# Order of the DMA queue, of the last output projections and of the first normalisations in a conditioned attention kernel

## The diff under test

The queue issues the reads of the probabilities directly behind their put, ahead of the store, and the put is in two parts, heads 0 and 1 first. From sequence 24 on the output projections leave the loop and stand between the pieces of the last two tiles. Sequences 25 to 27 are normalised earlier, and their modulation moves in part from ScalarE to VectorE (`HELD` = 24). At the start the first four normalisations come ahead of the copy of the vectors.

```diff
+        last_probs = [z[:, h, :] for h in range(HPT)]
-        h_banks = [score[0], score[1], score[2], score[3]]
-        o_banks = [bank_a, bank_t, bank_y, bank_b]
+        HELD = SEQS - 2 * GB
+        o_banks = dict(zip(range(HELD, SEQS), (bank_a, bank_b, bank_y, bank_a, bank_b, bank_y, bank_t, bank_a)))
+        def hpart(n):
+            return n % 2 if n < HELD else n % 4
...
             def put_probs(s):
-                sp.wait_ge(probs_blocked, MOVED * (s + 1))
                 if s > 0:
                     sp.wait_ge(p_moved, 64 * s)
-                sp.dma_start(p_dram[:, :], p_blocks[:, :]).then_inc(p_put, 16)
+                for first, end in ((0, 2), (2, MOVED)):
+                    sp.wait_ge(probs_blocked, MOVED * s + end)
+                    sp.dma_start(p_dram[...][:, :, first:end, :], p_blocks[...][:, :, first:end, :]).then_inc(p_put, 16)
             def move_probs(s):
...
-                sp.wait_ge(p_put, 16 * (s + 1))
+                sp.wait_ge(p_put, 32 * (s + 1))
...
-            for s in range(SEQS + 3):
-                if within(s - 1) and s - 1 < LAST:
-                    move_probs(s - 1)
-                if 0 <= s - 5 < SEQS - GB:
+            for s in range(LAST - 1):
+                if 0 <= s - 5:
                     move_z2(s - 5)
...
-                if s < LAST:
-                    put_probs(s)
+                put_probs(s)
+                move_probs(s)
                 if s - 6 >= 0:
                     store(s - 6)
...
+            move_z2(LAST - 6)
+            load_res(LAST - 4)
+            put_z2(LAST - 5)
+            move_z2(LAST - 5)
+            put_probs(LAST - 1)
+            move_probs(LAST - 1)
+            for n in range(HELD, SEQS - GB):
+                store(n)
+                load_res(n + GB)
...
# TensorE, start
-            nc.tensor.transpose(bank_t[:, 0:64], vec_rows[:, :], ident[0:64, 0:64]).then_inc(vec_turned, 1)
-            pe.wait_ge(vec_kept, 1)
+            nc.tensor.transpose(score[1][:, 0:64], vec_rows[:, :], ident[0:64, 0:64]).then_inc(vec_turned, 1)
...
# TensorE, after the loop (the loop now ends with s = 30, and projects out only sequences below HELD)
+            scores(LAST)
+            pe.wait_ge(pair_kept, LAST - 1)
+            turn_probs(LAST - 1, 3)
+            turn_z2(HELD + 3, bank_b)
+            project_out(HELD, o_banks[HELD])
+            turn_last_probs(0)
+            pe.wait_ge(u_done, HELD + 4)
+            project_out(HELD + 1, o_banks[HELD + 1], 0, 6)
+            pe.wait_ge(y_done, LAST - 1)
+            weigh(LAST - 1)
+            turn_last_probs(1)
+            turn_last_probs(2)
+            turn_last_probs(3)
+            turn_y(LAST - 1)
+            project_out(HELD + 1, o_banks[HELD + 1], 6, 3)
+            weigh(LAST)
+            project_out(HELD + 1, o_banks[HELD + 1], 9, 3)
+            pe.wait_ge(y_done, LAST)
+            project_out(HELD + 2, o_banks[HELD + 2], 0, 4)
+            turn_y(LAST)
+            project_out(HELD + 2, o_banks[HELD + 2], 4, 8)
+            pe.wait_ge(out_added, HELD + 1)
+            project_out(HELD + 3, o_banks[HELD + 3], 0, 6)
+            turn_z2(SEQS - GB, score[0])
+            project_out(HELD + 3, o_banks[HELD + 3], 6, 6)
+            for i in range(1, GB):
+                turn_z2(SEQS - GB + i, score[i])
             for n in range(SEQS - GB, SEQS):
-                turn_z2(n, h_banks[n % GB])
-            project_out(SEQS - 5, bank_b)
-            for n in range(SEQS - GB, SEQS):
...
+                project_out(n, o_banks[n])
...
# VectorE, start
             stats_z(0, GB)
+            for m in range(GB):
+                normalise_z(m)
             ve.wait_ge(vec_turned, 1)
-            V.tensor_copy(vec_cols[:, :], bank_t[:, 0:64]).then_inc(vec_kept, 1)
+            V.tensor_copy(vec_cols[:, :], score[1][:, 0:64]).then_inc(vec_kept, 1)
...
-            for m in range(GB):
-                normalise_z(m)
...
# VectorE, loop: step 29 normalises 26 and 27 as well; step 30 blocks z2 of 26 ahead of the
# probabilities and modulates 25
+                if s == LAST - 1:
+                    block_z2(s - 4)
+                block_probs(s, 0)
...
+                block_probs(s, 1)
+                if s == LAST - 1:
+                    modulate_moved(s - 5)
+                block_probs(s, 2)
...
+                if s == LAST - 2:
+                    normalise_y(s - 3)
+                    normalise_y(s - 2)
# VectorE, after the loop
+            silu(HELD + 1)
+            modulate_moved(HELD + 2)
+            for h in range(HPT):
+                maxima(LAST, h)
+            silu(HELD + 2)
+            modulate(HELD + 3, bank_b)
+            for h in range(HPT):
+                keep_last_probs(h)
+            silu(HELD + 3)
+            divide_y(LAST - 1)
+            stats_y(LAST - 1)
+            add_out(HELD, o_banks[HELD])
+            divide_y(LAST)
+            stats_y(LAST)
+            moments_y(G - 1)
+            add_out(HELD + 1, o_banks[HELD + 1])
...
```

More of the change, by code:

```diff
@@ L196, in within, with y_bank @@
             return 0 <= m < SEQS
+        def y_bank(s):
+            return bank_t if s == LAST else bank_y
         @block.sync
@@ L229, in put_probs @@
             def put_probs(s):
-                sp.wait_ge(probs_blocked, MOVED * (s + 1))
                 if s > 0:
                     sp.wait_ge(p_moved, 64 * s)
-                sp.dma_start(p_dram[:, :], p_blocks[:, :]).then_inc(p_put, 16)
+                for first, end in ((0, 2), (2, MOVED)):
+                    sp.wait_ge(probs_blocked, MOVED * s + end)
+                    sp.dma_start(p_dram[:, :].rearrange("p (c h e) -> p c h e", c=HPT, h=MOVED)[:, :, first:end, :],
+                                 p_blocks[:, :].rearrange("p (c h e) -> p c h e", c=HPT, h=MOVED)[:, :, first:end, :]).then_inc(p_put, 16)
             def move_probs(s):
@@ L308, in _ @@
                     load_mask_parts(s // KT + 1)
-                if GB <= s - 3 < SEQS:
+                if GB <= s - 3:
                     load_res(s - 3)
-                if s < LAST:
-                    put_probs(s)
+                put_probs(s)
+                move_probs(s)
                 if s - 6 >= 0:
                     store(s - 6)
-                if 0 <= s - 4 < SEQS - GB:
+                if 0 <= s - 4:
                     put_z2(s - 4)
@@ L318, in _ @@
                     put_z(s + 7)
-            for n in range(SEQS - GB + 1, SEQS):
+            move_z2(LAST - 6)
[7 more added lines that the diff above has]
+                load_res(n + GB)
+            for n in range(SEQS - GB, SEQS):
                 store(n)
@@ L360, in project_out @@
                     pe.wait_ge(h_split, n + 1)
-                hi, lo = hT_hi[part(n)], hT_lo[part(n)]
+                hi, lo = hT_hi[hpart(n)], hT_lo[hpart(n)]
                 last = products(bank[:, :], three(lambda k: hi[:, k, :], lambda k: lo[:, k, :],
@@ L410, in turn_probs, with turn_last_probs @@
                 last.then_inc(pair_turned, 1)
-            def turn_last_probs(h, bank):
+            def turn_last_probs(h):
                 pe.wait_ge(exp_done, HPT * LAST + h + 1)
@@ L415, in turn_last_probs @@
                     cols = slice(b * P, (b + 1) * P)
-                    last = nc.tensor.transpose(bank[:, cols], probs[h][:, cols], ident[:, :])
+                    last = nc.tensor.transpose(score[h][:, cols], last_probs[h][:, cols], ident[:, :])
                 last.then_inc(probs_turned, 1)
@@ L428, in weigh @@
                 turned = p_turns[:, :].rearrange("p (a h b n) -> p h b a n", a=GB, h=MOVED, b=GB)
+                into = y_bank(s)
                 for b in range(GB):
@@ L433, in weigh @@
                         moving = turned[:, h, b, :, :] if whole is None else whole[:, cols].rearrange("p (a n) -> p a n", a=GB)
-                        last = mm(bank_y[HD * h:HD * (h + 1), cols].rearrange("p (a n) -> p a n", a=GB),
+                        last = mm(into[HD * h:HD * (h + 1), cols].rearrange("p (a n) -> p a n", a=GB),
                                   v[g % 2][:, b, t * P + HD * h:t * P + HD * (h + 1)], moving, start=True, stop=True, tile_position=(0, HD * h))
@@ L440, in turn_y @@
                 for b in range(GB):
-                    last = nc.tensor.transpose(bank_y[:, b * P:(b + 1) * P], yT[:, b * P:(b + 1) * P], ident[:, :])
+                    last = nc.tensor.transpose(y_bank(s)[:, b * P:(b + 1) * P], yT[:, b * P:(b + 1) * P], ident[:, :])
                 last.then_inc(y_turned, 1)
@@ L504, in embed_sum @@
                 last.then_inc(emb_summed, 1)
-            for s in range(SEQS + 1):
-                if within(s):
-                    scores(s)
+            for s in range(LAST):
+                scores(s)
                 if s == 0:
@@ L515, in _ @@
                     turn_z(GB, bank_t)
-                if 0 < s <= LAST:
+                if 0 < s:
                     if s == 1:
@@ L542, in _ @@
                     project("k", s + 1)
```

(137 more changed lines are left out.)

## What the kernel has to compute

```python
# x (32, 128, 512), cond (32, 1024), mask (32, 128); 16 heads of 32 columns
xn = layer_norm(x, norm_w, norm_b)
q, k = xn @ q_w + q_b, xn @ k_w + k_b
att = softmax(q k^T + (1 - mask) * -1e6)          # per head, over the 128 keys
v = (xn @ v_w + v_b) * mask
y = att v
scale, shift = split(silu(cond) @ emb_w + emb_b, 2)
h = layer_norm(y, sb_norm_w, sb_norm_b) * (1 + scale) + shift
out = x + silu(h) @ out_w + out_b
```

## The kernel as it stood

| | before |
|---|---|
| median of 3 runs | 559.12 us (557.76 to 559.3) |
| profiled execution | 560.12 us, its span 558.3 us |
| TensorE busy | 510.3 us (91%) |
| VectorE busy | 400.4 us (72%) |
| ScalarE busy | 364.1 us (65%) |
| GpSimd busy | 155.3 us (28%) |
| mean granted TensorE clock | 0.979 |

### One profiled run, no edit

How to read it: one execution, slowest core, us unless ns; L and a number is a source line. 1 busy time by engine, 2 the same in 40 slices (tenths; PEclk the granted TensorE clock), 3 DMA queues, 4 the chain that set the end, 5 groups by cost and what they waited for, 6 DMA issues and landing times.

```text
span 558.3 us, 11808 instructions
## 1 busy us (share of the span) xinstructions
PE 510.3 (91%) x4143; PEld 391.8 (70%) x4143; DVE 400.4 (72%) x888; ACT 364.1 (65%) x1382; POOL 155.3 (28%) x149
## 2 busy tenths in 40 slices
PE   1998999989999999999999999999999999897577
PEld 1676776767777677777777777767776777666455
DVE  5755768688877777777778878777777666665393
ACT  1715576557776777778776777677777777676430
POOL 3121111032323222333324332222242222211145
PEclk9899999999999999999999999999999999997869
DMA  8743476446676777677776777577767566565213
GB/s 244 261 152 108 151 256 206 132 127 197 211 236 205 235 227 233 207 229 245 246 242 172 233 238 235 198 234 232 208 206 211 190 188 189 154 207 150 76 39 113
DMA packets 75922, 109.19 MB, mean 196 GB/s; under 512 B 8456, under 2 KB 48968, under 8 KB 75864
## 3 DMA queue, kind: packets, MB, share of 16 engines
q1 hardware_dynamic: 75592, 108.34, 62.2%
q0 software_dynamic: 160, 0.07, 0.1%
q10 hardware_dynamic: 112, 0.03, 0.0%
HBM read 63.01 MB, written 45.40 MB: 194 GB/s over the span
## 4 chain that ended last, share of the span: by engine, by line
PE 62%; ACT 18%; DVE 12%; POOL 3%; issue 3%; DMA 1%; ACTq 0%; DVEq 0%; POOLq 0%
PE bank_a L332 22%; PE bank_b L332 22%; ACT score L627 9%; PE score L391 4%; PE bank_y L434 4%; ACT probs L627 3%; PE bank_y L441 3%; PE bank_t L409 2%; DVE stats L900 2%; DVE y L892 2%; POOL rstd L744 1%; DVE y L913 1%; ACT q_T L598 1%; DVE late L930 1%; DMA yT<-in_mask_BxS_ff_dram 1%
## 5 line engine op out<-in xcount | busy, mean ns | idle before, releaser
L627 ACT ACTIVATE score<-score,neg_max 128x128 f32<-128x128 f32 x372 | 130.0, 369 | 0.4
L749 POOL TENSOR_TENSOR v<-v,mask_tab 128x512 f32<-128x512 f32 x32 | 33.4, 1045 | 230.9 <-DVE v L867 230.9
L656 ACT ACTIVATE hT_hi<-late 128x512 fp32r<-128x512 f32 x30 | 19.0, 632 | 108.0 <-DVE late L930 108.0
L627 ACT ACTIVATION_READ_ACCUMULATOR score<-score,neg_max 128x1 f32 x372 | 87.9, 236 | 0.0
L873 DVE TENSOR_REDUCE neg_max<-score 128x4 f32<-128x512 f32 x128 | 79.2, 677 | 3.9 <-PE score L400 3.9
L880 DVE STREAM_TRANSPOSE p_blocks<-score 128x512 f32<-128x512 f32 x93 | 65.8, 710 | 20.9 <-ACT score L627 20.6
L890 DVE RECIPROCAL rsum<-exp_sum 128x16 f32<-128x16 f32 x32 | 8.1, 252 | 78.0 <-PE bank_y L441 78.0
L744 POOL TENSOR_TENSOR rstd<-var,minus_half 128x1 f32<-128x1 f32 (+1 forms) x37 | 25.0, 680 | 114.4 <-DVE var L908 64.9
L332 PE MATMUL bank_a<-wo_hi,hT_hi 128*128 128x512 f32 x108 | 49.5, 459 | 7.4 <-POOL hT_lo L780 7.4
L332 PE MATMUL bank_a<-zT_hi,wq_hi 128*128 128x512 f32 x128 | 54.1, 423 | 0.2 <-DVE res L935 0.2
L776 POOL TENSOR_TENSOR res<-res,o_bias 128x512 f32<-128x512 f32 x32 | 52.1, 1630 | 0.4 <-DMA res<-in_x_dram 0.4
(11 more groups left out here) (182 smaller groups left out, 1213.5 us busy)
## 6 DMA issues: line engine op xcount, KB each, us to landing
p_dram<-p_blocks SPq DMA_DIRECT2D x31, 768.0 KB, 4.1
p_turns<-p_dram SPq DMA_DIRECT2D x124, 192.0 KB, 3.4
late<-z_dram SPq DMA_DIRECT2D x152, 64.0 KB, 3.1
z<-in_x_dram SPq DMA_DIRECT2D x32, 256.0 KB, 2.8
res<-in_x_dram SPq DMA_DIRECT2D x32, 256.0 KB, 3.0
out_dram<-res SPq DMA_DIRECT2D x32, 256.0 KB, 2.0
z_dram<-late SPq DMA_DIRECT2D x28, 256.0 KB, 2.0
z_dram<-z_blocks SPq DMA_DIRECT2D x20, 256.0 KB, 2.0
```

Source lines behind the costliest of these rows:

```text
L627: last = act_fn(into[:, cols], score[h][:, cols], ACT.Exp, bias=neg_max[:, s % 2, c:c + 1], accum_out=exp_sum[:, s % 2, c:c + 1])
L656: act_fn(hT_hi[part(n)][:, :, :], act[part(n)].rearrange("p (k n) -> p k n", k=KT), ACT.Copy).then_inc(hhi_done, 1)
L749: nc.gpsimd.tensor_tensor(mine, mine, mask_tab[:, m:m + 1].broadcast_to([P, D]), ALU.mult).then_inc(v_masked, 1)
```

## A guess before measuring

The prediction took TensorE as the bound in the middle of the span. From 559.1 us it took off 3.5 for the early reads, 1 for the start and 9 for the end, giving 545.6 us, range 538 to 555 us.

## On the chip

The edit cost 5.7% of the run time.

The changed kernel takes 590.53 us (median of 4 runs, 587.96 to 592.93) against 559.08 us before: ratio 1.0567, 95% interval 1.052 to 1.0614. It is 31 us slower. The profiled execution's span is 591.1 us against 558.3.

The account below looks back on a forecast made before the run.

Parts of the forecast that it names:

- a gain of 3.5 us: Middle: reads issued ahead of the store, in idle queue time, remove most of TensorE's 6.6 us wait; 3.5 us counted.
- Two puts in place of one: Put of the probabilities, in the queue: splitting it costs little, because the queue only stands idle there.
- The start: Start of the kernel: normalisation no longer waits for the vectors, so the 1.3 us wait for z goes; 1 us gained.
- The end: Last two tiles: held-back projection work lets the last turn of y end at 517 to 524 us; 9 us gained.
- The strongest way to the other side: Queue stands for puts, ScalarE starts late: 0.7 us in each of 26 steps, 18 us, making 563 us; slower: 0.08.

## Review

### Why the prediction was wrong

The kernel became 5.7% slower, 590.5 us against 559.1, because the reads of the probabilities were placed directly behind their put in the single, in-order DMA queue. The queue then stands through two landings in each pass, 4.0 us for the put of the probabilities and 4.2 us for the put of z2 (the normalised y), and a pass, from one put of the probabilities to the next, takes 17.0 us (8.2 us of landings and 8.8 us of issuing) where the step's work needs about 15.2. Over 16 passes that carry both z (the normalised x) and z2 this makes 37 us. With the reads alone moved behind their put in the old kernel, it took 592.5 us in its one run; with the reads alone put back in the changed kernel, 549.6 us. The cause is shown in both directions. With the moves of z and z2 issued under the landing of the probabilities' put, and the reads still ahead of the store, it took 567.0 us: most of the loss hangs on the uncovered landings, and not on the early reads as such.

- The prediction said that ahead of the store the queue only stands idle, so that with the reads issued there most of TensorE's 6.6 us of waits for the moved probabilities should go, and it counted a gain of 3.5 us. This is the step that failed. The queue was idle for 46.1 us in 10 steps ahead of the store, but that idle time was not free: the put of the probabilities landed under it, and the reads behind it covered the landing of z2's put. Moving the reads spent one cover and took away the other. TensorE's wait for the moved probabilities rose to 11.7 us, and 24.5 us without a named releaser came to it. The sum never added up a pass of the queue with its landings. The page before had a time for both, 4.1 us for the put of the probabilities and 2.0 us for z2's; with the 8.8 us of issuing in the changed kernel's pass these make 14.9 us, an estimate that is just under the 15.2 us of the work. So the sum would have shown that nothing is to spare, and not the size of the loss: that came when the reads, issued just ahead, took z2's landing from 2.0 to 4.3 us.
- Two puts in place of one were to cost the queue little, as it is idle. The size was right, the reason not, as the queue was the bound. With one put and all else changed the kernel took 589.0 us against 590.5, inside the uncertainty.
- The start was to bring 1 us. The direction was right, and the size is not settled. TensorE's wait of 1.3 us for z stands in both kernels with the old start and is gone in the changed kernel. The first put of the probabilities comes at 48.97 and 50.85 us in two kernels with the old start, and at 46.97 to 47.52 us in four with the new one, so that 1.5 to 3.9 us are won there.
- The end was to bring 9 us, with the last turn of y ending at 517 to 524 us instead of 529.9. The mechanism was right, and the size too large. With the reads put back, TensorE's 7.4 us of waits for the split of h in front of the output projections are gone (1.0 us remains in front of a later one), and the reciprocal behind the last turn of y starts at 520.33 us instead of 529.89. But that kernel was already 4.2 us ahead at the 30th put of the probabilities, and from there to the end it takes 65.3 us instead of 71.3, 6.0 us less. In the changed kernel itself only 3.2 us are won. There the move of sequence 26's z2 comes late: VectorE stands 2.40 us for it, with the maxima of the last tile behind.
- The strongest way to the other side was that the queue stands for each put to land, the moves behind it come late, ScalarE starts late, and it ends at 563 us. This was the right mechanism, with a chance of 0.08 for slower and 0.7 us in each of 26 steps, 18 us. It measured 2.3 us in each of 16 passes, 37 us, and ScalarE's wait for the moves of z2 went from 3.5 to 48.8 us over the span. Its sum was also off: 559.1 + 18 less the 10 us counted for start and end are 567 us, and 563.6 only if the 3.5 us from the early reads are taken off too, which this case denies.

The late move at the end of the changed kernel, first in the chain (start us, us, what), then as VectorE's own row with its wait in brackets: the put of z2 lands, its moves are issued and land, and only then come the modulation and the maxima.

```profile
537.88 2.01 DMA z_dram<-late
...
541.26 3.04 DMA late<-z_dram
...
544.41 2.70 DVE late L970 x4
547.11 2.40 DVE neg_max L910 x4
```

```profile
544.41 2.70 DVE L970 TENSOR_SCALAR late<-late,mod_tab 128x128 f32<-128x128 f32 x4 [2.40 <-DMA late<-z_dram]
```

What stays open: how the 9.6 us that the kernel with the reads put back wins over the old one divide between the put in two and the new start and end, as the put in two was not taken away there. By stretches of the two profiled executions, 10.2 us apart, it wins 2.8 us up to the 10th put, loses 1.1 us in the 16 passes, and wins 2.5 us from the 26th to the 30th put and 6.0 us behind it. Why a landing takes longer behind the reads is open as well.

### What to carry to other kernels

In a queue that carries put-and-read-back pairs of several streams, write down one pass as a sum: every issue, and every landing that has nothing issued between the put and the wait for it. Take for a landing what it takes behind the transfers that the new order puts ahead of it (here 4.3 us in place of 2.0); where no trace shows that, a sum close to the step's work is a warning. Compare that sum with the step's work before moving anything earlier; an idle stretch of the queue may be the cover of a landing. The Trainium skill says in "DMA: Bandwidth & Descriptors", section "Rules for kernel authors", to issue a DMA early, compute, and wait on its semaphore late. This case's traces agree: with the wait right behind the put the kernel took 590.5 us, and with a store and two puts between them 549.6 us.

### What the runs showed of the hardware

The landing of a transfer depends on what was issued just before it. The put of z2, 256 KB, landed in a median of 2.0 us where only a store of 256 KB had been issued shortly before (1.2 us before it in the pass shown), and in 4.3 us where four reads of 192 KB and the store had been issued directly ahead; with the reads alone put back it was 2.0 us again. The store of 256 KB, issued right behind the reads, went from 2.0 to 4.2 us in the same way. The Trainium skill states in "DMA: Bandwidth & Descriptors", section "Queues, rings and completion order", that each DMA engine takes the descriptors of a ring in ring order; these landings agree with that, though no run here looked inside the rings.

Cutting a put of 768 KB in two raised the packets under 2 KB from 48376 to 80616, and the time did not change beyond the uncertainty (588.96 against 590.53 us). Both kernels stood for landings in the queue, so this says nothing of a kernel that is bound by the bytes it moves.
